# Key blocks that share a score bank, a whole-bias table with reversed queries, shorter last units, and jobs placed by a table

**Trace summary.** The page is one execution under the profiler, slowest core; times in us unless marked ns, Lnnn a source line. Parts: engine busy times, 40 slices in busy tenths (PEclk is TensorE's granted clock), DMA queues, the critical chain, the costliest instruction groups (busy, mean ns, idle before and its releaser), DMA issues.

```text
span 360.8 us, 5741 instructions
## 1 busy us (share of the span) xinstructions
PE 318.1 (88%) x1728; PEld 137.7 (38%) x1728; DVE 256.8 (71%) x773; ACT 235.4 (65%) x485; POOL 142.3 (39%) x205
## 2 busy tenths in 40 slices
PE   4699975999999899899988999999999989998392
PEld 3442422555343343234323444443334423423240
DVE  3545671747749958676768978878789597786586
ACT  2345883889974776587745786788757885774022
POOL 3541120102108660138156551085286313654446
PEclk9998995999999987699989987999999998999678
DMA  6618968124924930005914940028449200010001
GB/s 207 174 48 208 194 179 247 58 60 121 236 54 146 224 70 2 1 8 171 214 16 143 221 105 0 0 70 224 89 144 222 73 2 0 1 31 1 0 9 49
DMA packets 30685, 36.31 MB, mean 101 GB/s; under 512 B 3256, under 2 KB 17080, under 8 KB 30656
## 3 DMA queue, kind: packets, MB, share of 16 engines
q1 hardware_dynamic: 30080, 35.69, 39.9%
q10 hardware_dynamic: 576, 0.26, 0.3%
HBM read 23.87 MB, written 12.08 MB: 100 GB/s over the span
## 4 chain that ended last, share of the span: by engine, by line
PE 50%; DVE 25%; ACT 9%; DMA 8%; issue 5%; SPq 2%; POOL 0%; DVEq 0%
PE jobp L637 12%; PE o_acc L568 12%; PE score L555 8%; DVE score L809 8%; ACT wts L696 7%; PE jobp L599 4%; DMA rows_dram<-k_hi 3%; DVE xn L853 3%; DVE ymix L922 3%; PE jobp L630 3%; PE jobp L657 2%; DMA rows_dram<-q_lo 2%; PE jobp L592 2%; DVE stats L840 2%; DMA ymix<-in_L_ffn_w_out 2%
## 5 line engine op out<-in xcount | busy, mean ns | idle before, releaser
L696 ACT ACTIVATE wts<-score,far 128x512 f32<-128x512 f32 (+3 forms) x384 | 193.4, 589 | 69.7 <-DVE score L809 57.9
L809 DVE TENSOR_TENSOR score<-score,bias_near 128x384 f32<-128x384 f32 (+2 forms) x320 | 119.0, 436 | 33.4 <-PE score L555 33.0
L507 POOL TENSOR_TENSOR ymix<-ymix 128x512 f32<-128x512 f32 (+2 forms) x84 | 69.4, 826 | 82.3 <-DVE ymix L922 77.9
L555 PE MATMUL score<-q_stack,k_stack 64*128 64x512 f32 (+3 forms) x352 | 82.1, 426 | 10.1 <-ACT wts L696 4.5
L568 PE MATMUL o_acc<-wts,v_pad 128*32 128x512 f32 (+3 forms) x768 | 86.8, 525 | 2.3 <-DVE oT L821 1.4
L555 PEld LDWEIGHTS score<-q_stack,k_stack 64*128 64x128 f32 x352 | 39.9, 193 | 74.9 <-issue 47.5
L637 PE MATMUL jobp<-mm_e,xn2T 128*128 128x512 f32 x116 | 65.5, 669 | 0.0
L922 DVE TENSOR_TENSOR ymix<-jobp,gates 128x512 f32<-128x512 f32 x56 | 38.0, 686 | 20.4 <-PE jobp L637 19.6
L637 PEld LDWEIGHTS jobp<-mm_e,xn2T 128*128 128x128 f32 x116 | 20.0, 201 | 31.9 <-issue 27.7
L455 POOL TENSOR_TENSOR rstd<-mv,eps_t 128x4 f32<-128x4 f32 x16 | 3.2, 201 | 69.3 <-DVE mv L843 69.3
L568 PEld LDWEIGHTS o_acc<-wts,v_pad 128*32 128x32 f32 x768 | 15.4, 109 | 26.5 <-issue 18.7
(11 more groups left out here) (92 smaller groups left out, 272.3 us busy)
## 6 DMA issues: line engine op xcount, KB each, us to landing
k_stack<-rows_dram SPq DMA_DIRECT2D x32, 256.0 KB, 5.7
q_stack<-rows_dram SPq DMA_DIRECT2D x28, 256.0 KB, 6.4
rows_dram<-k_hi SPq DMA_DIRECT2D x16, 256.0 KB
xs<-in_L_attn_x SPq DMA_DIRECT2D x8, 256.0 KB, 7.9
rows_dram<-k_lo SPq DMA_DIRECT2D x8, 256.0 KB
rows_dram<-q_hi SPq DMA_DIRECT2D x7, 256.0 KB
rows_dram<-q_lo SPq DMA_DIRECT2D x7, 256.0 KB
out<-xs SPq DMA_DIRECT2D x7, 256.0 KB, 2.3
```

The source lines that it names most:

```text
L507: then_wait(pool.tensor_tensor(y[:, 0:n], y[:, 0:n], y[:, n:2 * n], ALU.add))
L555: pe.matmul(score[bank][:, 0:n], keys, queries, start=True, stop=True).then_inc(scored[bank], 1)
L696: act.activation(wts[:, number % 2, j, 0:n], score[bank][:, 0:n], ACT.Silu, bias=far[:, h:h + 1], scale=HD ** -0.5).then_inc(weighed[bank], 1)
L809: dve.tensor_tensor(scores, scores, bias_near[:, 4 * quad + j, c0:c0 + near], ALU.add)\
```

**Starting point.**

| | before |
|---|---|
| time, median of 3 runs | 362.77 us |
| profiled execution: its own time, its span | 364.07 us, 360.8 us |
| PE (TensorE matmul) busy | 318.1 us, 88% |
| DVE (VectorE) busy | 256.8 us, 71% |
| ACT (ScalarE) busy | 235.4 us, 65% |
| POOL (GpSimd) busy | 142.3 us, 39% |
| chain that ended last, by engine | PE 50%, DVE 25%, ACT 9%, DMA 8%, issue 5% |

**Task.**

```python
def attn(x, Wq, Wk, Wv, Wu, rel_bias):       # 8 heads of 16
    Q, K, V = silu(x @ Wq), silu(x @ Wk), silu(x @ Wv)      # each split into heads
    U = x @ Wu
    scores = einsum('bhsd,bhtd->bhst', Q, K)
    scores = (scores + rel_bias[pos_q - pos_k + 255].T) / sqrt(16)   # index clamped: past 255 keys back, one value
    scores = where(causal == 0 or key_mask == 0, NEG, scores)
    return merge_heads(silu(scores) @ V) * silu(U)
def ffn(x, w_gate, w_in, w_out):
    gates = softmax of the top 2 of (x @ w_gate.T), 0 elsewhere
    return sum over e of gates[:, e] * ((x @ w_in[e].T) @ w_out[e].T)
x = x + attn(layernorm(x))
x = x + ffn(layernorm(x))
```

**Modification.** A group becomes a step. In a full unit the blocks of 384 and 128 queries share one score bank, so that each step is 512 or 256 columns wide and there are 80 steps instead of 96; the values' matmuls stay one for each block. The last 512 queries become two units of 256, with two key blocks to each step. Queries are laid out in reversed order (`Q` is projected from `xn1T` read backwards), so that the bias table is read from DRAM straight in its final orientation, and the flip matrix and its six `FLIP` matmul jobs go. Where the whole bank is near, `bias_near` (512 wide, far value filled in by Pool) holds the whole bias and ScalarE adds none; else `bias_rel` holds the bias less the far value. The top two come from VectorE's sort of eight (`max`) with ranks for ties. Pool normalises, but for batch 0's first norm and the last unit's second. Experts 4 to 7 are loaded from ScalarE's queue once their buffer is free. The last two tiles' experts are scaled and summed straight from the banks (`mix_last`). A fixed table names the jobs beside each step in place of the planner.

```diff
+UNITS = [(b, HT * half, HT) for b in range(B - 1) for half in range(2)] + [(B - 1, 0, HT), (B - 1, HT, 2), (B - 1, HT + 2, 2)]
...
+def part(u, kb):
+    b, f, tiles = UNITS[u]
+    return u, kb, P * (f + tiles - max(kb, f)), P * (f + tiles - kb)
+def steps(u):
+    b, f, tiles = UNITS[u]
+    last = f + tiles - 1
+    if tiles == HT:
+        blocks = [(kb,) for kb in range(last - 2)] + [(last - 2, last), (last - 1,)]
+    else:
+        blocks = [(kb, kb + 1) for kb in range(0, last, 2)]
+    return [(quad, [part(u, kb) for kb in kbs]) for quad in range(QUADS) for kbs in blocks]
 HEADS = PAIRS[0] + PAIRS[1]
 SCORE_BANKS = 5
...
+def parts_of(group):
+    quad, parts = STEPS[group]
+    return quad, [p + (sum(q[2] for q in parts[:i]),) for i, p in enumerate(parts)]
...
+def all_near(group):
+    return all(total <= BANK for u, kb, n, total, c in parts_of(group)[1])
+def some_near(group):
+    return any(total - n < NEAR for u, kb, n, total, c in parts_of(group)[1])
+def norm_on_dve(job):
+    return job[:2] == ("norm1", 0) or job == ("norm2", LAST)
...
+BESIDE = [
+    [("V", 0, 1), ("MASK", 0, 1), ("stats1", 1, 0)],
+    [],
+    [("M", 0), ("M", 1), ("U", 0, 1)],
+    [],
+    [("T1", 1, 0), ("K", 1, 0)],
+    [],
+    [("stats2", 0), ("SEL", 0)],
+    [("Q", 1, 0), ("stats1", 1, 1)],
...
+AFTER = [
+    [("SEL", 8), ("stats2", 8)],
+    [],
+    [("T2", 7)],
+    [],
+    [("FF", 3, 2, 0), ("norm2", 8), ("LOG", 7), ("FF", 3, 2, 1), ("best", 7, 0), ("T2", 8), ("tanh", 7),
+     ("best", 7, 1), ("FF", 3, 3, 0), ("gates", 7), ("FF", 3, 3, 1), ("FF", 3, 4, 0), ("FF", 3, 4, 1),
+     ("FF", 3, 5, 0), ("FF", 3, 5, 1), ("LOG", 8), ("FF", 3, 6, 0), ("best", 8, 0), ("best", 8, 1)],
+    [("gates", 8), ("FF", 3, 7, 0), ("tanh", 8), ("FF", 3, 6, 1), ("MIX",)],
+    [],
+    [],
+    [],
+    [("FF", 3, 7, 1)],
+]
+TIMELINE = [(None, jobs) for jobs in BEFORE] + list(zip(ORDER, BESIDE)) + [(None, jobs) for jobs in AFTER]
...
+        def normalise(eng, args, ln):
+            b, tiles = rows_of(args, ln)
+            if b > 0:
+                wait_filled(eng, ("T2", unit_before(args[0])) if ln else ("T1", b - 1, args[1]))
+            dst = xn2 if ln else xn1
+            for t in tiles:
+                ins = eng.tensor_scalar(dst[:, t, :], xs[:, b, t, :], mv[:, ln, t, 0:1], rstd[:, ln, t:t + 1],
+                                        ALU.subtract, ALU.mult)
+            ins.then_inc((normed1, normed2)[ln], 1)
...
             def load_expert(e):
-                if e >= 4:
-                    wait_filled(sp, ("M", e - 4))
                 wout_e, win_e = expert_in(e)
...
             load_expert(0)
             load_x(0, 1)
-            load_expert(1)
             sp.dma_start(far_row[:], rel_bias[2 * MAXLEN - 2:, :].to_broadcast([P, H])).then_inc(far_in, 16)
+            sp.wait_ge(ext_set, 2)
             wait_drained(sp, ("RB",))
             sp.dma_start(bias_dram, ext[:]).then_inc(ext_out, 16)
+            load_expert(1)
             sp.wait_ge(ext_out, 16)
             for quad in range(QUADS):
-                half_heads = bias_rev[:, 4 * quad * NEAR:4 * (quad + 1) * NEAR].rearrange("p (j c) -> p j c", j=4)
-                sp.dma_start(half_heads, bass.AP(bias_dram.tensor, quad * BANK, [[1, P], [2 * BANK, 4], [1, NEAR]]))\
+                sp.dma_start(bias_near[:, 4 * quad:4 * quad + 4, BANK - NEAR:BANK],
+                             bass.AP(bias_dram.tensor, quad * BANK, [[1, P], [2 * BANK, 4], [1, NEAR]]))\
                     .then_inc(bias_in[quad], 16)
             write_rows(0, 0, 1)
-            write_rows(0, 1, 0)
             load_x(1, 0)
             load_stack(0, 0, 1)
+            write_rows(0, 1, 0)
+            write_rows(0, 1, 1)
             load_stack(0, 1, 0)
-            write_rows(0, 1, 1)
...
             load_x(1, 1)
-            load_stack(0, 1, 1)
             load_expert(2)
             load_expert(3)
-            for e in range(4, E):
-                load_expert(e)
             sp.dma_start(wg_s[:], w_gate.rearrange("e d -> d e"), allow_slow_non_contiguous=True).then_inc(wg_in, 16)
             for b in range(1, B):
...
-            def scale(unit, ln):
-                n = SCALES.index((unit, ln))
+            def scale(args, ln):
...
                 pool.wait_ge(averaged, n + 1)
-                if unit[0] > 0:
...
                 pool.tensor_tensor(rstd[:, ln, ts], rstd[:, ln, ts], mhalf[:, ts], ALU.pow).then_inc(scaled, 1)
+                if not norm_on_dve((("norm1", "norm2")[ln],) + args):
+                    pool.wait_ge(scaled, n + 1)
+                    normalise(pool, args, ln)
...
-            pool.memset(v_pad[:], 0.0).then_inc(zeroed, 1)
+            pool.wait_ge(far_in, 16)
+            by_quad = bias_near[:].rearrange("p (q j) c -> p q j c", q=QUADS)
+            pool.tensor_copy(by_quad[:, :, :, 0:BANK - NEAR], far_heads.to_broadcast([P, QUADS, H // 2, BANK - NEAR]))\
+                .then_inc(tail_ready, 1)
...
+                    elif kind == "REL":
+                        for quad in range(QUADS):
+                            pool.wait_ge(bias_in[quad], 16)
+                        for quad in range(QUADS):
+                            pool.tensor_tensor(bias_rel[:, 4 * quad:4 * quad + 4], bias_near[:, 4 * quad:4 * quad + 4, BANK - NEAR:BANK - P],
+                                               far_heads[:, quad].to_broadcast([P, H // 2, NEAR - P]), ALU.subtract)\
+                                .then_inc(rel_ready, 1)
...
-                        pe.wait_ge(kpad_ready, QUADS)
...
+                    for half in range(2):
+                        if USES.get(("q", b, half), [None])[0] == group:
+                            pe.wait_ge(stack_in[0][half], 64 * stacks_loaded(b + 1, half, 0))
+                        if USES["k", b, half][0] == group:
+                            pe.wait_ge(stack_in[1][half], 64 * stacks_loaded(b + 1, half, 1))
                 bank, before = PLACE[group, j]
                 if before:
                     pe.wait_ge(weighed[bank], before)
-                pe.matmul(score[bank][:, 0:n], keys, queries, start=True, stop=True).then_inc(scored[bank], 1)
+                for u, kb, n, total, c in parts:
+                    half, q0 = first_column(u)
+                    if u == 0:
+                        keys, queries = kpad[rows32, quad, kb * P:(kb + 1) * P], qk32[0][rows32, q0:q0 + n]
...
-                    ins = pe.matmul(bank[:], w[:], xn1T[:, half * HALF:(half + 1) * HALF], start=True, stop=True)
+                    rows = xn1T[:, half * HALF:(half + 1) * HALF]
+                    ins = pe.matmul(bank[:], w[:], rows[:, ::-1] if kind == "Q" else rows, start=True, stop=True)
...
                     pe.wait_ge(wout_in[e % 4], 16 * (e // 4 + 1))
                     for c in range(HC):
                         ins = pe.transpose(bank[:, c * P:(c + 1) * P], expert_in(e)[0][:, c * P:(c + 1) * P], ident[:])
@@ -663,60 +731,53 @@
             for i, (group, jobs) in enumerate(TIMELINE):
                 before = TIMELINE[i - 1][0] if i > 0 else None
                 after = TIMELINE[i + 1][0] if i + 1 < len(TIMELINE) else None
-                if group and after:
+                if group is not None and after is not None:
                     for j in PAIRS[0]:
                         scores(after, j)
...
             def weigh(group, j):
-                b, half, quad, g = group
-                kb, q0, n = GROUPS[half][g]
...
+                if group >= WTS and j == HEADS[0]:
+                    act.wait_ge(pv_done, group - WTS + 1)
                 h = 2 * j + quad
                 bank = PLACE[group, j][0]
-                act.activation(wts[:, number % 2, j, 0:n], score[bank][:, 0:n], ACT.Silu,
-                               bias=far[:, h:h + 1], scale=HD ** -0.5).then_inc(weighed[bank], 1)
+                weights = wts[:, group % WTS, j, 0:n]
+                if all_near(group):
...
             def add_bias(group, j):
-                b, half, quad, g = group
-                kb, q0, n = GROUPS[half][g]
+                quad, parts = parts_of(group)
...
+                if group in REL_GROUPS[:QUADS] and j == HEADS[0]:
+                    dve.wait_ge(rel_ready, QUADS)
                 wait_scored(dve, group, j)
-                scores = score[PLACE[group, j][0]][:, 0:near]
-                dve.tensor_tensor(scores, scores, bias_near[:, 4 * quad + j, c0:c0 + near], ALU.add)\
-                    .then_inc(biased[PLACE[group, j][0]], 1)
+                bank = PLACE[group, j][0]
+                for u, kb, n, total, c in parts:
+                    if all_near(group):
+                        near, bias = 0, bias_near[:, 4 * quad + j, BANK - total:BANK - total + n]
+                    else:
+                        near = total - NEAR
+                        bias = bias_rel[:, 4 * quad + j, 0:n - near]
```

(121 more changed lines are left out.)

467 lines of the change are left out of this document (225 added, 242 removed), and 43 rows, old and new, of tables (BEFORE, BESIDE).

**Predicted.** It took TensorE's work to bound the middle. From 362.8 us, less 5 (ScalarE and VectorE relief), 7 (flips) and 9 (end), plus 2 (narrow units), came 344, stated as 346 for holes in the table, between 334 and 357.

**After the run.** Faster: a run takes 10.7% less time than it did.

The changed kernel took 328.9 us (median of 8 runs, 323.5 to 335.1) against 364.3 us for the kernel before. The ratio is 0.893, 95% interval 0.879 to 0.907; a second set of runs gave 0.907 (0.885 to 0.929). Some runs of each kernel were disturbed and longer (the changed kernel's undisturbed ones average 325.9 us): the ratios leave them out, the medians do not, and where a difference from the changed kernel is given as a range, one end is that of the medians and the other that of the undisturbed runs' means.

A forecast was written before the change was run, and what follows sets the result against it.

The forecast's parts named there:

- lighter ScalarE and VectorE: Prologue and middle: less ScalarE and VectorE work closes part of TensorE's 28 us of idle time; 5 us off.
- the flips: Prologue and first groups: TensorE loses the FLIP matmuls, 8.2 us busy, about 7 us of it elapsed.
- the end: After the last values matmul: two tiles instead of four halve the closing chain, earlier tiles' experts fill gaps; 9 us off.
- narrow last units: Last units: narrower units cost TensorE perhaps 2 us of extra loads and short matmuls.
- The step that failed: Prologue and middle: little ScalarE and VectorE relief is on the path, closing only part of 28 us; counted 5 us.
- a loss for the table: Jobs beside the steps: a table placed leaves some holes, so 346 us was said instead of 344.
- strongest way to the other side: Each batch: late stacks and third expert's weights, Pool's norms delaying projections; 10 us new waits, about 375 us; slower by over 1%: 0.05.
- that rival's other two parts: TensorE's order: waiting longer than 6.1 us for the third expert's weights, and Pool's norms delaying the projections; no separate chances.
- the third expert's wait: TensorE's order: weights come later against a faster first unit, so it waits longer than the 6.1 us before.
- the experts that the prediction saw filling the gaps: End: earlier tiles' experts fill gaps in the shortened last chain, part of the 9 us off.

**Why the prediction was wrong.**

It gave 346 us, in a range of 334 to 357, as the sum of some 5 us for lighter ScalarE and VectorE, 7 for the flips, 9 at the end, less 2 for narrow last units. The kernel took 328.9 us, 35 us less than before. The main cause is fewer steps and lighter work on ScalarE and VectorE, beside places that fit them: with merged blocks, norms on Pool and the sorted top two all undone the changed kernel took 354.8 us, so these three are worth 26 to 29 us at the table's places, not 5.

**The step that failed** is "Little of this is on the path: ScalarE's and VectorE's relief can only close part of those 28 us", the 28 us being TensorE's idle time in the prologue and the middle. It was priced at 5 us, and the lighter top two was not in it at all. The step took TensorE's busy time for work and its idle time for all that could be won. Neither held:

- With half of every expert matmul's columns left out of the kernel before, a cut of 25 us in that group's busy time, it took 357.5 us, 1.0% less, while the busy time of the score matmuls, which the cut does not touch, rose from 82.1 to 90.3 us. With 16 us of VectorE's scaling left out, 0.2% less, within its interval of nothing. So neither of these amounts of work set the time. ScalarE's work was not cut by itself in any run.
- The busy time of TensorE went from 318.1 to 288.5 us although only 8.2 us of flips had left it. Nearly all of the rest came off the score matmuls, 82.1 to 61.8 us over the same columns. At full clock four of them of one shape took 0.73 us in one group and 1.09 us in the next, so busy time also holds time without multiplying, most likely that in which scores and weights pass from TensorE to VectorE, to ScalarE and back; and it holds matmuls at half clock. The prediction built on this figure, and the share was 88% in both kernels, 32 us apart. The Trainium skill, Perfetto Trace Analysis, section Identifying the Most-Contended Engine, says that the matmul busy share is no good measure of how close a kernel is to its roofline, because pipelined instructions look smaller in the trace; no run here shows a roofline, but the share told nothing of these 32 us either.

The reading that fits these runs, though no one of them isolates it, is that the time is set by the passing from engine to engine in each step, each engine following one order. Every merged step drops a round of it (undoing the merge alone: 340.7 us, 12 to 14 more), and shorter work on VectorE or ScalarE shortens the rounds that remain (norms back on VectorE: 335.0 us, 6 to 9 more; old top two: 335 to 349 us).

**Why relief counts only with its places.** In the kernel before, the norms on Pool and the sorted top two gave between nothing and 1.2% with the old places (ratio 0.997, 0.990 to 1.005; medians 359.7 against 364.2 us) and 2.8% (0.972, 0.961 to 0.983) once the planner knew of the lower costs and moved 96 of 231 jobs. That the old places had left room for the work that went is the likely reading; what is shown is that the order alone made the difference between these two kernels (359.7 and 354.3 us, with the same busy time on VectorE, ScalarE and Pool). Whether the new order would help without the relief was not run. The prediction asked whether the engines had room and not whether the order would use it, and it added 2 us as a loss for the table.

**The places** are needed but are no cause by themselves. The new steps with the old places took 383.6 us, slower than the kernel before: a unit now goes by faster, and TensorE waited 24.9 us for query stacks that were still on their way through DRAM. The old groups with the table's places took 373.3 us, also slower. The prediction's strongest way to the other side, late stacks, was therefore a real mechanism; the table's earlier splits avoid it, since with the splits alone at the table's places the kernel took 365.6 us and the stacks' wait was gone. Of that rival's other two parts, the third expert's wait went from 6.1 us to none, and the norms on Pool did delay the transposes behind them: TensorE waited 9.9 us for them and 5.9 us for those left on VectorE, where it had waited 7.9 us for all norms on VectorE before.

**Flips:** 7 us predicted; the kernel before without them took 358.6 us, some 6 us less. Right.

**The end:** 9 us predicted; with the last 512 queries as one unit again the changed kernel took 334.5 us, 4 to 6 more, with spreads that overlap. The direction was right as far as this shows, the size too large: the end behind the last gate takes 25.8 us where it took 29.9, and 27.0 with the last queries as one unit. In the kernel before as in the changed one twelve expert jobs lie behind that gate, so the experts that the prediction saw filling the gaps stood there already. The 2 us for narrow units were not measured apart.

Three parts at 26 to 29, the flips at 6 and the last units at 4 to 6 make 36 to 41 us, against 35 measured by the medians and 34 to 39 by the two ratios. No run put the bias operand, the old prologue or the old loads of the experts back, so what these give stays open, and so does the clock's share. The changed kernel's mean granted clock was 0.925 to 0.978 in its first four runs with spans of 332.9 down to 321.3 us, against 0.92 before, so each hundredth goes with about 2.2 us; some 6 us of the gain may go with TensorE's denser middle, where its clock stood at 1.00 from 80 to 240 us. With the three parts undone it was 0.92 to 0.93, so this share would lie within their 26 to 29 us. No run separated it from the rest.

**What to carry to other kernels.**

Where engines hand banks round in a fixed order, test whether an engine's work bounds the time by leaving half of some of it out, before any sum is built on busy or idle shares. Place the jobs anew after every change of costs, and judge the change only then: the same relief gave about 1% at most with old places and 2.8% with new ones. When steps get faster, count how many of them cover each DMA round trip, because places that were safe before may no longer be.

**What the runs showed of the hardware.**

**A busy TensorE can stand at half clock.** Windows of another run of the changed kernel (span 324.4 us), in its first unit:

```profile
core 0: us, PE busy (x) PEld busy (x) DVE busy (x) ACT busy (x) POOL busy (x), PEclk, DMA share, GB/s
24.00:28.00 4.00, 2.52 (x10) 1.59 (x9) 4.00 (x9) 2.54 (x5) 1.90 (x2) 0.89 0.71 173
28.00:32.00 4.00, 4.00 (x28) 2.94 (x31) 1.20 (x5) 1.81 (x4) 1.22 (x2) 0.50 0.85 211
32.00:36.00 4.00, 4.00 (x16) 1.14 (x8) 3.59 (x16) 2.44 (x6) 0.87 (x2) 0.50 0.67 235
36.00:40.00 4.00, 4.00 (x26) 2.62 (x26) 1.30 (x2) 1.13 (x3) 3.49 (x5) 0.50 1.01 250
40.00:44.00 4.00, 4.00 (x32) 2.46 (x31) 0.71 (x2) 1.13 (x3) 0.00 (x0) 0.90 1.06 224
```

After a stretch with 2.52 of 4 us busy the granted clock falls to 0.50 (1.2 GHz) and stays there for 12 us in which TensorE shows no gap at all; 4.8 of these 12 us are float32 scores over 32 rows of the array. From 40 us on it is back, at 0.90 and then 1.00. With the filler of a constant between those scores the half-clock stretch lasted from 28 to 56 us, with 4.00 of every 4 us busy. Here, 12 and 28 us without a gap in the rows passed before the clock was back; what held it down is not shown.

**The bias operand of an activation costs time.** Of the same shape, 128 by 512 in float32, SiLU took 698 ns with the far bias as a per-partition operand and 600 ns without: 98 ns. The Trainium skill, ScalarE: Activation LUTs, section What ACT_TABLE_LOAD costs, gives about 93 ns for such an operand, and the trace agrees. The whole-bias table takes the operand off 200 of 320 activations; the prediction did not count that, and ScalarE's busy time fell by 24.5 us (235.4 to 210.9) where it had 17. ScalarE's busy time gains less from it than the 98 ns, since neighbours overlap (75.1 us for 128 is 587 ns each, 74.2 for 120 is 618).
